# Ending a three-pass graph kernel: the last banks take two groups at once, the last unit two column halves

## The chip, the cores and the metric

One core of one Trainium2 chip. The metric is device time in microseconds of one execution, the median of three runs.

## What is computed

With x of 4096 x 128 and a dense matrix adj of 4096 x 4096, cut to what matters:

```python
x_spec = einsum('nk,nc->kc', adj, x)                      # first product
out    = einsum('nk,kc->nc', adj, exp(-evals*t)[:, None] * x_spec)   # second
x = layernorm(x + out)
d = adj.sum(axis=1) ** -0.5
h = (d[:, None] * adj * d[None, :]) @ x                   # third product
return layernorm(x + h @ W.T + b)
```

## The kernel before, in words

Each product streams adj once (64 MB) in 64 units of 128 x 2048 elements. A unit of the second and third product holds, for one group of four 128-row tiles of the nodes (8 groups) and one PSUM bank of 512 output nodes (8 banks), the 512 x 512 block of adj that joins them. Products keep nearly full float32 precision by splitting: ScalarE rounds a unit to `high` (`split_high`, L187), VectorE subtracts to get `low` (`split_low`, L421), and TensorE does four products of 512 columns each of high with the low part of the weights (L335), high with high (L338) and low with high (L344). The weights (`stat_high`, `stat_low`) are the nodes of the group, split likewise; two sets are held.

All orders are written out by hand, engine by engine; semaphores count. Units are numbered 0 to 63 within the third product and run group by group, in each group bank by bank, so all eight banks are finished by the last group, units 56 to 63. Raw buffers are 10 deep, high 6, low 5: ScalarE's split of unit u waits for unit u - 6 to be done, VectorE's for unit u - 5. SP loads raw units in the same order.

For each finished bank the third product has a tail. ScalarE evacuates the bank (`evacuate`, L210). TensorE multiplies the four tiles by W (`weigh`, L361, eight instructions), placed between the products of the next unit before its L344, back into the same bank. VectorE adds it to the nodes scaled by d (`add_layer`, four L473), then for the bank before computes the shift (`scales`, L455), then the statistics of this bank (`row_stats`, L446, L449, L451). GpSimd raises var_eps to the power -1/2 (rstd, L405). ScalarE normalises four rows of 128 x 128 (`finish`, `normalise`, L227) and SP stores 256 KB (L168). VectorE's queue has all 64 splits first and the eight rounds behind them:

```python
            for k in range(BANKS):
                add_layer(k)
                if k:
                    scales(GROUPS + k - 1)
                row_stats(GROUPS + k)
            scales(NORMS - 1)
```

ScalarE evacuates banks 0 to 7, with two splits in between, and normalises bank k - 4 behind the evacuation of bank k, banks 4 to 7 at the end.

Of the kernel before, what the change touches and what calls it, by code (L numbers as in the profile page):

```python
# [5 lines left out]
def spectral_gcn_kernel(  # L6
# [9 lines left out]
):  # L16

# [30 lines left out]
    EPS = 1e-5  # L48

    ctx = ExitStack()  # L50
    with ctx:
# [62 lines left out]
        rstd_ready = sem("rstd_ready")  # L114
        scales_ready = sem("scales_ready")
# [18 lines left out]
        def _(sp):  # L134
# [4 lines left out]
            def load(u):  # L139
# [3 lines left out]
                if pas == 0:  # L143
                    tile, h = divmod(s, HALVES)
                    source = adj[tile * P:(tile + 1) * P, h * UNIT:(h + 1) * UNIT]
                else:
                    source = adj_t[s * P:(s + 1) * P, :]
# [17 lines left out]
            for k in range(BANKS):  # L165
# [3 lines left out]
            sp.wait_ge(stored, 16 * BANKS)  # L169

        @block.scalar
        def _(act):
# [27 lines left out]
            def evacuate(c):  # L200
                pas, k = divmod(c, BANKS)
                if pas > 0:
                    act.wait_ge(products_done, pas * PASS + LAST + k + 1)
# [6 lines left out]
                act.activation(evac[c % EVACS][:, :], psum[k][:, :], ACT.Copy).then_inc(evacuated, 1)  # L210

# [11 lines left out]
            def normalise(c):  # L223
                g = c % GROUPS
                for m in range(GROUP):
# [43 lines left out]
            for u in range(2 * PASS + HIGHS, 2 * PASS + LAST + HIGHS):  # L269
                split_high(u)  # L270
                g = (u - 2 * PASS) // BANKS + 1
                if g < GROUPS and u % BANKS == 6:
                    scale(g)
                if g < GROUPS and u % BANKS == 7:
                    normalise(g).then_inc(normed, 1)

            for k in range(BANKS):
                evacuate(2 * BANKS + k)
                if 2 * PASS + LAST + HIGHS + k < UNITS:
                    split_high(2 * PASS + LAST + HIGHS + k)  # L280
                if k >= 4:
                    finish(k - 4)
            for k in range(4, BANKS):
                finish(k)

        @block.tensor
        def _(pe):
# [35 lines left out]
            def bank_products(u, between=None):  # L323
                G, k = divmod(u, BANKS)
                pas, g = divmod(G, GROUPS)
# [20 lines left out]
                mm.then_inc(products_done, 1)  # L346

# [35 lines left out]
            for u in range(2 * PASS + 1, 2 * PASS + LAST):  # L383
                bank_products(u)

            pe.wait_ge(weights_loaded, 32)
            bank_products(2 * PASS + LAST)
            for k in range(1, BANKS):
                bank_products(2 * PASS + LAST + k, between=lambda: weigh(2 * BANKS + k - 1))
            weigh(3 * BANKS - 1)  # L390

        @block.gpsimd
        def _(pool):
# [9 lines left out]
            for c in range(NORMS):  # L403
                pool.wait_ge(var_ready, c + 1)
                pool.tensor_tensor(rstd[:, c, :], var_eps[:, c, :], minus_half[:, 0:GROUP], ALU.pow)\  # L405
                    .then_inc(rstd_ready, 1)

        @block.vector
        def _(dve):
# [33 lines left out]
            def row_stats(c):  # L443
                g = c % GROUPS
                for m in range(GROUP):
                    last = dve.bn_stats(stats[:, c, m, :], nodes[:, g * GROUP + m, :])  # L446
                step_done(last)
                for m in range(GROUP):
                    last = dve.bn_aggr(moments[:, c, m, :], stats[:, c, m, :])  # L449
                step_done(last)  # L450
                dve.tensor_scalar(var_eps[:, c, :], moments[:, c, :, 1], EPS, None, ALU.add).then_inc(var_ready, 1)  # L451
# [17 lines left out]
            def add_layer(k):  # L469
                dve.wait_ge(turned, 2 * BANKS + k + 1)  # L470
# [5 lines left out]
                step_done(last)  # L476
# [48 lines left out]
            for k in range(BANKS):  # L525
# [3 lines left out]
                if k == 0:  # L529
                    dve.wait_ge(bank_read, BANKS + 1)  # L530
                    row_stats(0)
# [4 lines left out]
                if k == 6:  # L536
                    dve.wait_ge(bank_read, BANKS + 2)
                    row_stats(1)
            dve.wait_ge(bank_read, 2 * BANKS)
            dve.wait_ge(weights_loaded, 32)  # L540
            for u in range(2 * PASS + LOWS, UNITS):
# [3 lines left out]
                if u % BANKS == 1 and 1 < g < GROUPS:  # L545
                    row_stats(g)
                if u % BANKS == (5 if g == 1 else 4) and g < GROUPS:
                    scales(g)
                if u % BANKS == 5:
                    add_bias(h)  # L550
                if u % BANKS == 7 and g < GROUPS:
                    stat_low_part(2 * GROUPS + g)

            dve.wait_ge(bias_added, GROUPS)
            for k in range(BANKS):
# [38 lines left out]
```

## Time and profile before

| | us |
|---|---|
| median of 3 runs (563.11 to 563.21) | 563.15 |
| the profiled execution | 563.05 |
| its span, first to last instruction | 561.2 |
| TensorE busy | 540.6 (96%) |
| VectorE busy | 496.2 (88%) |
| ScalarE busy | 434.7 (77%) |
| GpSimd busy | 40.2 (7%) |

A timeline row has the start, the time from the first start to the last end of a few like instructions that follow each other (xN), engine, line, operation, result and operands, and in brackets the idle time before with what ended it. PE is TensorE, DVE VectorE, ACT ScalarE, POOL GpSimd. Products are pipelined, so ends overlap starts by some tenths of a microsecond. The difference of 1.85 between time and span lies outside the traced instructions.

### The profile page before, as it was taken

What the parts mean: (1) busy time and instruction counts of PE and PEld (TensorE: products, weight loads), DVE (VectorE), ACT (ScalarE), POOL (GpSimd) and SP (SyncE); (2) the same over time, 40 slices, a digit from 0 to 9 for tenths busy, and PEclk for the clock granted to TensorE, in tenths of its full rate; (3) what the DMA queues carried; (4) which work ended last, traced back from release to release, by engine and by line L of the source; (5) the groups of instructions that cost most, each with busy time, mean ns of one, the idle gap of its engine ahead of it and who ended that gap; (6) DMA issues with size and microseconds to landing.
All of it is one profiled execution on the core that took longest, in us unless ns stands there. A gap on an engine that the chain in (4) does not pass through costs nothing.

```text
span 561.2 us, 6481 instructions
## 1 busy us (share of the span) xinstructions
PE 540.6 (96%) x2432; PEld 447.8 (80%) x2432; DVE 496.2 (88%) x455; ACT 434.7 (77%) x402; POOL 40.2 (7%) x24
## 2 busy tenths in 40 slices
PE   2999999999999999999999999999999999999992
PEld 2888888888888888888888888888888888888881
DVE  3889899899898899888888888998999999998795
ACT  4878777878887967777777777879888978878646
POOL 0000000000000000500000000222022021020022
PEclk9999999999999999999999999999999999999997
DMA  8999999999999999999999999989999999994013
GB/s 284 424 419 420 422 420 417 423 419 420 420 420 421 422 420 422 422 420 420 422 419 417 420 419 421 361 322 337 374 394 415 402 370 378 399 364 196 0 39 113
DMA packets 30847, 208.19 MB, mean 371 GB/s; under 512 B 3680, under 2 KB 3936, under 8 KB 5984
## 3 DMA queue, kind: packets, MB, share of 16 engines
q1 hardware_dynamic: 30240, 207.63, 91.3%
q8 instruction: 19, 0.31, 0.2%
q10 hardware_dynamic: 576, 0.15, 0.1%
q14 instruction: 12, 0.10, 0.1%
HBM read 205.67 MB, written 2.10 MB: 370 GB/s over the span
## 4 chain that ended last, share of the span: by engine, by line
PE 92%; DVE 2%; issue 1%; POOL 1%; DMA 1%; ACT 1%; POOLq 0%; ACTq 0%; SPq 0%; DVEq 0%
PE bank L344 20%; PE bank L338 20%; PE bank L335 20%; PE bank L298 10%; PE bank L301 10%; PE bank L305 10%; PE bank L353 1%; POOL rstd L405 1%; DMA raw<-in_adj_dram 1%; DVE stats L446 1%; DVE moments L449 0%; ACT high L184 0%; PE bank L316 0%; PE bank L317 0%; PE bank L320 0%
## 5 line engine op out<-in xcount | busy, mean ns | idle before, releaser
L421 DVE TENSOR_TENSOR low<-raw,high 128x2048 fp32r<-128x2048 f32 x192 | 436.6, 2289 | 48.4 <-PE bank L344 20.0
L187 ACT ACTIVATE high<-raw 128x2048 fp32r<-128x2048 f32 x128 | 243.2, 1915 | 61.3 <-PE bank L344 59.6
L184 ACT ACTIVATE high<-raw 128x2048 fp32r<-128x2048 f32 x64 | 122.9, 1921 | 36.4 <-DMA raw<-in_adj_dram 36.4
L344 PE MATMUL bank<-low,stat_high 128*128 128x512 f32 x512 | 138.4, 392 | 0.0
L335 PE MATMUL bank<-high,stat_low 128*128 128x512 f32 x512 | 137.2, 390 | 0.0
L338 PE MATMUL bank<-high,stat_high 128*128 128x512 f32 x512 | 136.9, 389 | 0.0
L338 PEld LDWEIGHTS bank<-high,stat_high 128*128 128x128 f32 x512 | 96.1, 188 | 20.1
L335 PEld LDWEIGHTS bank<-high,stat_low 128*128 128x128 f32 x512 | 95.9, 188 | 20.0
L344 PEld LDWEIGHTS bank<-low,stat_high 128*128 128x128 f32 x512 | 95.0, 188 | 18.9
L298 PE MATMUL bank<-high,stat_low 128*128 128x512 f32 x248 | 67.6, 395 | 10.1 <-ACT high L184 10.1
L301 PE MATMUL bank<-high,stat_high 128*128 128x512 f32 x248 | 67.1, 393 | 0.0
L305 PE MATMUL bank<-low,stat_high 128*128 128x512 f32 x248 | 67.1, 393 | 0.0
L298 PEld LDWEIGHTS bank<-high,stat_low 128*128 128x128 f32 x248 | 47.4, 191 | 20.0 <-issue 10.1
L305 PEld LDWEIGHTS bank<-low,stat_high 128*128 128x128 f32 x248 | 47.1, 190 | 9.9
L301 PEld LDWEIGHTS bank<-high,stat_high 128*128 128x128 f32 x248 | 47.1, 190 | 9.9
L405 POOL TENSOR_TENSOR rstd<-var_eps,minus_half 128x4 f32<-128x4 f32 x16 | 32.0, 1999 | 290.8 <-DVE var_eps L451 290.8
L210 ACT ACTIVATE evac<-bank 128x512 f32<-128x512 f32 x24 | 14.2, 596 | 18.6 <-PE bank L344 17.0
L227 ACT ACTIVATE nodes<-nodes,shift,rstd 128x128 f32<-128x128 f32 x64 | 25.9, 481 | 0.7 <-DVE shift L455 0.7
L402 POOL TENSOR_TENSOR row_pow<-row_safe,minus_half 128x32 f32<-128x32 f32 x1 | 7.4, 7419 | 225.1 <-DVE row_safe L519 225.1
L217 ACT ACTIVATE scaled<-nodes,d_shift,d_rstd 128x128 f32<-128x128 f32 x32 | 13.1, 481 | 3.0 <-DVE d_shift L460 3.0
L428 DVE TENSOR_TENSOR stat_low<-nodes,stat_high 128x512 fp32r<-128x512 f32 x16 | 10.9, 684 | 5.0 <-ACT stat_high L198 5.0
L446 DVE BATCH_NORM_STATS2 stats<-nodes 128x6 f32<-128x128 f32 x64 | 13.8, 279 | 0.1
(39 smaller groups left out, 123.9 us busy)
## 6 DMA issues: line engine op xcount, KB each, us to landing
raw<-in_adj_t_dram SPq DMA_DIRECT2D x128, 1024.0 KB, 8.4
raw<-in_adj_dram SPq DMA_DIRECT2D x64, 1024.0 KB, 21.2
nodes<-in_x_dram SPq DMA_DIRECT2D x8, 256.0 KB, 21.1
nodes<-in_x_dram SPq DMA_DIRECT2D x2, 1024.0 KB, 9.5
out_dram<-nodes SPq DMA_DIRECT2D x8, 256.0 KB, 2.1
w_t_sb<-in_w_t_dram ACTq DMA_DIRECT2D x1, 64.0 KB, 9.2
bias_row<-in_b_dram ACTq DMA_DIRECT2D x1, 64.0 KB, 10.3
evals_sb<-in_evals_dram ACTq DMA_DIRECT2D x1, 16.0 KB, 3.7
```

The lines of the kernel that those rows point to most:

```text
L184: act.activation(high[u % HIGHS][:, :], raw[u % RAWS][:, :], ACT.Copy, accum_out=row_parts[:, tile:tile + 1, h]).then_inc(high_ready, 1)
L187: act.activation(high[u % HIGHS][:, :], raw[u % RAWS][:, :], ACT.Copy).then_inc(high_ready, 1)
L227: last = act.activation(rows, rows, ACT.Identity, bias=shift[:, c, m:m + 1], scale=rstd[:, c, m:m + 1])
L298: pe.matmul(psum[h * HALF_BANKS + q][:, :], s_low, a_high[:, cols], start=(tile == 0), stop=False)
L301: pe.matmul(psum[h * HALF_BANKS + q][:, :], s_high, a_high[:, cols], start=False, stop=False)
L305: mm = pe.matmul(psum[h * HALF_BANKS + q][:, :], s_high, a_low[:, cols], start=False, stop=False)
L335: pe.matmul(psum[k][:, :], s_low[:, m, :], a_high[:, cols], start=(g == 0 and m == 0), stop=False)
L338: pe.matmul(psum[k][:, :], s_high[:, m, :], a_high[:, cols], start=False, stop=False)
L344: mm = pe.matmul(psum[k][:, :], s_high[:, m, :], a_low[:, cols], start=False, stop=(g == GROUPS - 1 and m == GROUP - 1))
L405: pool.tensor_tensor(rstd[:, c, :], var_eps[:, c, :], minus_half[:, 0:GROUP], ALU.pow)\
L421: dve.tensor_tensor(low[u % LOWS][:, :], raw[u % RAWS][:, :], high[u % HIGHS][:, :].bitcast(fp32), ALU.subtract).then_inc(low_ready, 1)
L446: last = dve.bn_stats(stats[:, c, m, :], nodes[:, g * GROUP + m, :])
```

## The change

In the third product the last two groups are interleaved: after groups 0 to 5 come group 6 and group 7 for banks 0 to 4 (units 48 to 52 and 53 to 57), then both groups for bank 5, for bank 6 and for bank 7 (units 58 to 63). Rows of adj are loaded in that order. Scaling, statistics and normalising of group 7 are issued one to two units earlier. VectorE does splits 59 to 63 one by one ahead of rounds 0 to 4 instead of all ahead of round 0. ScalarE's evacuations and normalisings stand at new places, given by the table `finish_at`.

The last unit is done in two halves of 256 columns. The first goes to bank 7; then ScalarE evacuates the whole bank. The second goes to the free bank 1, and VectorE adds it to the evacuated half (`close_second_half`). Tiles 0 and 1 of the last bank are weighed between the second half's products, tiles 2 and 3 after that addition; adds, statistics, rstd and shifts go two tiles at a time. Tile 31 is normalised by VectorE, tile 30 by ScalarE, and the last store is issued in two halves of 128 KB.

```diff
+    PAIRED = 3
+    HALF = GROUP // 2
+    HALF_BANK = BANK // 2
+    LAST_TILE = TILES - GROUP
+    LAST_BANKS = [0, 0, 2, 3]
+
+    order = [(g, k) for g in range(GROUPS - 2) for k in range(BANKS)]
+    order += [(g, k) for g in (GROUPS - 2, GROUPS - 1) for k in range(BANKS - PAIRED)]
+    order += [(g, k) for k in range(BANKS - PAIRED, BANKS) for g in (GROUPS - 2, GROUPS - 1)]
+    ends = [2 * PASS + order.index((GROUPS - 1, k)) for k in range(BANKS)]
+    ended_by = {u: k for k, u in enumerate(ends)}
...
+            for h in range(2):
+                if h == 0:
+                    sp.wait_ge(result_ready, BANKS)
+                else:
+                    sp.wait_ge(result_ready, BANKS + 1)
+                    sp.wait_ge(last_normed, 1)
+                first = LAST_TILE + h * HALF
+                sp.dma_start(out[:, first * C:(first + HALF) * C].rearrange("p (m c) -> p m c", m=HALF),
+                             nodes[:, first:first + HALF, :]).then_inc(stored, 16)
+            sp.wait_ge(stored, 16 * (BANKS + 1))
...
+            def evacuate_first_half():
+                act.wait_ge(half_done, 1)
+                act.wait_ge(turned, 3 * BANKS - EVACS)
+                act.activation(evac[(3 * BANKS - 1) % EVACS][:, :], psum[BANKS - 1][:, :], ACT.Copy)\
+                    .then_inc(half_evacuated, 1)
...
+                if u == 2 * PASS + LAST - 3:
+                    scale(GROUPS - 1)
+                if u == 2 * PASS + LAST - 2:
+                    normalise(GROUPS - 1).then_inc(normed, 1)
+
+            finish_at = {ends[4]: [0], ends[4] + 1: [1], ends[5] + 1: [2], ends[6]: [3, 4], ends[6] + 1: [5]}
+            for u in range(ends[0], UNITS - 1):
+                if u in ended_by:
+                    evacuate(2 * BANKS + ended_by[u])
+                if u + HIGHS < UNITS:
+                    split_high(u + HIGHS)
+                for k in finish_at.get(u, ()):
+                    finish(k)
+            evacuate_first_half()
+            finish(BANKS - 2)
+            act.wait_ge(half_scales, 1)
+            normalise(NORMS - 1, range(HALF)).then_inc(result_ready, 1)
+            act.wait_ge(half_scales, 2)
+            normalise(NORMS - 1, range(HALF, HALF + 1)).then_inc(result_ready, 1)
...
+            def half_products(h, between=None):
+                u, k, G = UNITS - 1, BANKS - 1, 3 * GROUPS - 1
+                s_high, s_low = stat_high[G % STATS], stat_low[G % STATS]
+                a_high, a_low = high[u % HIGHS], low[u % LOWS]
+                to = psum[1 if h else k][:, h * HALF_BANK:(h + 1) * HALF_BANK]
+                if h:
+                    pe.wait_ge(layer_added, 4)
+                pe.wait_ge(high_ready, u + 1)
+                for m in range(GROUP):
+                    cols = slice(m * BANK + h * HALF_BANK, m * BANK + (h + 1) * HALF_BANK)
+                    pe.matmul(to, s_low[:, m, :], a_high[:, cols], start=(h == 1 and m == 0), stop=False)
+                for m in range(GROUP):
+                    cols = slice(m * BANK + h * HALF_BANK, m * BANK + (h + 1) * HALF_BANK)
+                    pe.matmul(to, s_high[:, m, :], a_high[:, cols], start=False, stop=False)
+                if between:
+                    between()
+                pe.wait_ge(low_ready, u + 1)
+                for m in range(GROUP):
+                    cols = slice(m * BANK + h * HALF_BANK, m * BANK + (h + 1) * HALF_BANK)
+                    mm = pe.matmul(to, s_high[:, m, :], a_low[:, cols], start=False, stop=(m == GROUP - 1))
+                mm.then_inc(half_done, 1)
+
+            def weigh_tile(m):
+                cols = slice(m * P, (m + 1) * P)
+                return pe.matmul(psum[LAST_BANKS[m]][:, cols],
+                                 evac[(3 * BANKS - 1) % EVACS][:, cols], w_t_sb[:, :], start=True, stop=True)
+
+            def weigh_first_half():
+                pe.wait_ge(half_evacuated, 1)
+                for m in range(HALF):
+                    mm = weigh_tile(m)
+                mm.then_inc(tile_turned, 1)
...
+            for u in range(ends[0] + 1, UNITS - 1):
+                if u - 1 in ended_by:
+                    bank_products(u, between=lambda: weigh(2 * BANKS + ended_by[u - 1]))
+                else:
+                    bank_products(u)
+            half_products(0)
+            half_products(1, between=weigh_first_half)
+            pe.wait_ge(half_evacuated, 2)
+            for m in range(HALF, GROUP):
+                weigh_tile(m).then_inc(tile_turned, 1)
...
+            def layer(k):
+                dve.wait_ge(turned, 2 * BANKS + k + 1)
+                add_layer(k)
+                dve.wait_ge(layer_added, k + 1)
+                if k:
+                    scales(GROUPS + k - 1)
+                row_stats(GROUPS + k).then_inc(var_ready, 1)
+
+            def half_shift(h):
+                members = slice(h * HALF, (h + 1) * HALF)
+                dve.wait_ge(half_rstd, h + 1)
+                dve.scalar_tensor_tensor(out=shift[:, NORMS - 1, members], in0=moments[:, NORMS - 1, members, 0],
+                                         scalar=-1.0, in1=rstd[:, NORMS - 1, members], op0=ALU.mult, op1=ALU.mult)\
+                    .then_inc(half_scales, 1)
+
+            def close_second_half():
+                dve.wait_ge(half_evacuated, 1)
+                dve.wait_ge(half_done, 2)
+                rest = evac[(3 * BANKS - 1) % EVACS][:, HALF_BANK:BANK]
+                dve.tensor_tensor(rest, psum[1][:, HALF_BANK:BANK], rest, ALU.add).then_inc(half_evacuated, 1)
+
+            def add_last(m):
+                tile = LAST_TILE + m
+                return dve.scalar_tensor_tensor(out=nodes[:, tile, :], in0=group_tiles(psum[LAST_BANKS[m]][:, :])[:, m, :],
+                                                scalar=d_inv[:, tile:tile + 1], in1=nodes[:, tile, :],
+                                                op0=ALU.mult, op1=ALU.add)
...
-            for u in range(2 * PASS + LOWS, UNITS):
+            for u in range(2 * PASS + LOWS, ends[0] + LOWS + 1):
                 split_low(u)
...
+                if u == 2 * PASS + LAST - BANKS:
+                    row_stats(GROUPS - 1).then_inc(var_ready, 1)
...
+                if u == 2 * PASS + LAST - BANKS + 3:
+                    scales(GROUPS - 1)
...
+                    stat_low_part(3 * GROUPS - 1)
+            add_bias(GROUPS - 1)
 
             dve.wait_ge(bias_added, GROUPS)
-            for k in range(BANKS):
-                add_layer(k)
-                if k:
-                    scales(GROUPS + k - 1)
-                row_stats(GROUPS + k)
-            scales(NORMS - 1)
+            for k in range(BANKS - 1):
+                if ends[0] + LOWS + 1 + k < UNITS:
+                    split_low(ends[0] + LOWS + 1 + k)
+                layer(k)
+            dve.wait_ge(tile_turned, 1)
+            add_last(0)
+            add_last(1).then_inc(layer_added, 1)
+            scales(GROUPS + BANKS - 2)
+            close_second_half()
+            dve.wait_ge(layer_added, BANKS)
+            row_stats(NORMS - 1, 0, HALF).then_inc(half_var, 1)
+            for m in range(HALF, GROUP):
+                dve.wait_ge(tile_turned, m)
+                last = add_last(m)
+            last.then_inc(layer_added, 1)
+            dve.wait_ge(layer_added, BANKS + 1)
+            row_stats(NORMS - 1, HALF, GROUP).then_inc(half_var, 1)
+            half_shift(0)
+            half_shift(1)
+            dve.wait_ge(half_scales, 2)
+            tile = TILES - 1
+            dve.tensor_scalar(nodes[:, tile, :], nodes[:, tile, :], rstd[:, NORMS - 1, GROUP - 1:GROUP],
+                              shift[:, NORMS - 1, GROUP - 1:GROUP], ALU.mult, ALU.add).then_inc(last_normed, 1)
```

**VectorE, end of the third product.** L421 and L515 are the splits, L473 and L566 the adds, L466 and L560 the bias. Before:

```order
L421 TENSOR_TENSOR low<-raw,high 128x2048 [waits products_done,high_ready] x6
L466 TENSOR_TENSOR nodes<-nodes,bias_row 128x512 [waits normed]
L421 TENSOR_TENSOR low<-raw,high 128x2048 [waits products_done,high_ready] x2
L473 SCALAR_TENSOR_TENSOR nodes<-bank,d_inv,nodes 128x128 [waits turned,bias_added]
L473 SCALAR_TENSOR_TENSOR nodes<-bank,d_inv,nodes 128x128 x3
```

Now:

```order
L515 TENSOR_TENSOR low<-raw,high 128x2048 [waits products_done,high_ready] x5
L560 TENSOR_TENSOR nodes<-nodes,bias_row 128x512 [waits normed]
L515 TENSOR_TENSOR low<-raw,high 128x2048 [waits products_done,high_ready,bias_added]
L566 SCALAR_TENSOR_TENSOR nodes<-bank,d_inv,nodes 128x128 [waits turned]
L566 SCALAR_TENSOR_TENSOR nodes<-bank,d_inv,nodes 128x128 x3
L540 BN_STATS stats<-nodes 128x6 [waits layer_added]
```

The first round moved in front of the last four splits; the next four rounds follow one split each.

**ScalarE, its last instructions.** L210 is the evacuation before, L248 bank 7's now; L227 and L266 normalise. Before, around bank 7's evacuation:

```order
L227 ACTIVATE nodes<-nodes,shift,rstd 128x128 [waits scales_ready]
L227 ACTIVATE nodes<-nodes,shift,rstd 128x128 x3
L210 ACTIVATE evac<-bank 128x512 [waits turned,products_done]
L227 ACTIVATE nodes<-nodes,shift,rstd 128x128 [waits scales_ready]
L227 ACTIVATE nodes<-nodes,shift,rstd 128x128 x3
```

Now:

```order
L266 ACTIVATE nodes<-nodes,shift,rstd 128x128 [waits scales_ready]
L266 ACTIVATE nodes<-nodes,shift,rstd 128x128 x3
L248 ACTIVATE evac<-bank 128x512 [waits turned,half_done]
L266 ACTIVATE nodes<-nodes,shift,rstd 128x128 [waits scales_ready]
L266 ACTIVATE nodes<-nodes,shift,rstd 128x128 x3
L266 ACTIVATE nodes<-nodes,shift,rstd 128x128 [waits half_scales]
L266 ACTIVATE nodes<-nodes,shift,rstd 128x128
L266 ACTIVATE nodes<-nodes,shift,rstd 128x128 [waits half_scales]
```

In front of bank 7's evacuation stood bank 2's rows; now bank 5's stand there, and bank 6's alone follow it whole.

## Rows read from the trace of the kernel before

**Rows 1.** Timeline, 515 to 519 us (start, us, engine, line, idle before):
```profile
515.06 1.07 PE L344 MATMUL bank<-low,stat_high 128*128 128x512 f32 x4
...
517.78 1.07 PE L344 MATMUL bank<-low,stat_high 128*128 128x512 f32 x4
...
518.95 2.29 DVE L421 TENSOR_TENSOR low<-raw,high 128x2048 fp32r<-128x2048 f32 x1 [0.33 <-PE bank L344]
```

**Rows 2.** The same timeline, last products of units 57 and 58:
```profile
526.75 1.17 PE L344 MATMUL bank<-low,stat_high 128*128 128x512 f32 x4
...
530.37 1.17 PE L344 MATMUL bank<-low,stat_high 128*128 128x512 f32 x4
```

**Rows 3.** The same timeline, VectorE's last split and rounds 0 and 1:
```profile
531.65 2.29 DVE L421 TENSOR_TENSOR low<-raw,high 128x2048 fp32r<-128x2048 f32 x1 [1.33 <-PE bank L344]
...
533.86 1.12 DVE L473 SCALAR_TENSOR_TENSOR nodes<-bank,d_inv,nodes 128x128 f32<-128x128 f32 x4
...
536.41 1.12 DVE L473 SCALAR_TENSOR_TENSOR nodes<-bank,d_inv,nodes 128x128 f32<-128x128 f32 x4
...
537.70 0.16 DVE L455 SCALAR_TENSOR_TENSOR shift<-moments,rstd 128x4 f32<-128x4 f32 x1 [0.17 <-POOL rstd L405]
537.78 0.86 DVE L446 BATCH_NORM_STATS2 stats<-nodes 128x6 f32<-128x128 f32 x4
...
539.17 1.12 DVE L473 SCALAR_TENSOR_TENSOR nodes<-bank,d_inv,nodes 128x128 f32<-128x128 f32 x4
```

**Rows 4.** The same timeline, bank 7 from its evacuation to its normalised rows:
```profile
549.71 0.60 ACT L210 ACTIVATE evac<-bank 128x512 f32<-128x512 f32 x1 [1.50 <-PE bank L344]
...
550.36 1.16 PE L361 MATMUL bank<-w_t_sb,evac 128*128 128x128 f32 x8 [0.69 <-ACT evac L210]
...
552.97 1.12 DVE L473 SCALAR_TENSOR_TENSOR nodes<-bank,d_inv,nodes 128x128 f32<-128x128 f32 x4
...
555.65 0.17 DVE L451 TENSOR_SCALAR var_eps<-moments 128x4 f32<-128x4 f32 x1
555.90 1.01 POOL L405 TENSOR_TENSOR rstd<-var_eps,minus_half 128x4 f32<-128x4 f32 x1 [1.75 <-DVE var_eps L451]
556.94 0.16 DVE L455 SCALAR_TENSOR_TENSOR shift<-moments,rstd 128x4 f32<-128x4 f32 x1 [1.12 <-POOL rstd L405]
557.14 1.65 ACT L227 ACTIVATE nodes<-nodes,shift,rstd 128x128 f32<-128x128 f32 x4 [0.69 <-DVE shift L455]
```

**Rows 5.** Busy time by stretch (from:to, length, then each engine's; PEclk, DMA share, GB/s):
```profile
555.00:562.00 7.00, 0.00 (x0) 0.00 (x0) 0.92 (x8) 3.10 (x8) 1.01 (x1) 0.52 0.30 112
```

**Rows 6.** Groups by line and shape (busy us, mean ns | idle before):
```profile
L227 ACT ACTIVATE nodes<-nodes,shift,rstd 128x128 f32<-128x128 f32 x64 | 25.9, 481 | 0.7 <-DVE shift L455 0.7
...
L441 DVE TENSOR_TENSOR nodes<-bank,nodes 128x512 f32<-128x512 f32 x8 | 5.5, 683 | 0.0
```

**Rows 7.** Rstd: line L405 (ns min/median/max), then its first, as the timeline has it:
```profile
L405 POOL TENSOR_TENSOR rstd<-var_eps,minus_half x16: 1007/1998/2994, 350.6 to 555.9; 128x4 f32<-128x4 f32 x16
...
350.62 2.99 POOL L405 TENSOR_TENSOR rstd<-var_eps,minus_half 128x4 f32<-128x4 f32 x1 [116.53 <-DVE var_eps L451]
...
353.65 0.16 DVE L455 SCALAR_TENSOR_TENSOR shift<-moments,rstd 128x4 f32<-128x4 f32 x1 [0.30 <-POOL rstd L405]
```

**Rows 8.** Line L168, the eight stores:
```profile
DMA to landing us min/median/max: 2.0/2.1/2.4
```

**Rows 9.** TensorE's first products in the timeline; busy time by stretch after its last:
```profile
10.09 2.04 PE L298 MATMUL bank<-high,stat_low 128*128 128x512 f32 x4 [10.09 <-ACT high L184]
...
553.00:555.00 2.00, 0.00 (x0) 0.00 (x0) 1.83 (x10) 2.00 (x6) 1.01 (x1) 1.00 0.55 206
555.00:557.00 2.00, 0.00 (x0) 0.00 (x0) 0.81 (x8) 1.45 (x4) 1.01 (x1) 0.58 0.35 131
```

**Rows 10.** Costliest groups on the page, the 32-column power:
```profile
L402 POOL TENSOR_TENSOR row_pow<-row_safe,minus_half 128x32 f32<-128x32 f32 x1 | 7.4, 7419 | 225.1 <-DVE row_safe L519 225.1
```

More of the change, by code:

```diff
@@ L146, in load @@
                 else:
-                    source = adj_t[s * P:(s + 1) * P, :]
+                    row = s if pas == 1 else order[s][0] * BANKS + order[s][1]
+                    source = adj_t[row * P:(row + 1) * P, :]
                 sp.dma_start(raw[u % RAWS][:, :], source).then_inc(raw_loaded[u % RAWS], 16)
@@ L221, in scale, with normalise @@
                 stat_high_part(2 * GROUPS + g)
-            def normalise(c):
+            def normalise(c, members=range(GROUP)):
                 g = c % GROUPS
-                for m in range(GROUP):
+                for m in members:
                     rows = nodes[:, g * GROUP + m, :]
@@ L382, in _ @@
             bank_products(2 * PASS, between=lambda: turn(2 * BANKS - 1))
-            for u in range(2 * PASS + 1, 2 * PASS + LAST):
+            for u in range(2 * PASS + 1, ends[0] + 1):
                 bank_products(u)
             pe.wait_ge(weights_loaded, 32)
[L387 to L390, printed above, removed]
+            for u in range(ends[0] + 1, UNITS - 1):
[8 more added lines that the diff above has]
+                weigh_tile(m).then_inc(tile_turned, 1)
         @block.gpsimd
@@ L402, in _ @@
             pool.tensor_tensor(row_pow[:, :], row_safe[:, :], minus_half[:, :], ALU.pow).then_inc(row_pow_ready, 1)
-            for c in range(NORMS):
+            for c in range(NORMS - 1):
                 pool.wait_ge(var_ready, c + 1)
@@ L406, in _ @@
                     .then_inc(rstd_ready, 1)
+            for h in range(2):
+                pool.wait_ge(half_var, h + 1)
+                members = slice(h * HALF, (h + 1) * HALF)
+                pool.tensor_tensor(rstd[:, NORMS - 1, members], var_eps[:, NORMS - 1, members], minus_half[:, 0:HALF],
+                                   ALU.pow).then_inc(half_rstd, 1)
         @block.vector
@@ L441, in add_residual, with row_stats @@
                 dve.tensor_tensor(rows, group_tiles(psum[k][:, :]), rows, ALU.add).then_inc(bank_read, 1)
-            def row_stats(c):
+            def row_stats(c, first=0, end=GROUP):
                 g = c % GROUPS
-                for m in range(GROUP):
+                for m in range(first, end):
                     last = dve.bn_stats(stats[:, c, m, :], nodes[:, g * GROUP + m, :])
                 step_done(last)
-                for m in range(GROUP):
+                for m in range(first, end):
                     last = dve.bn_aggr(moments[:, c, m, :], stats[:, c, m, :])
                 step_done(last)
-                dve.tensor_scalar(var_eps[:, c, :], moments[:, c, :, 1], EPS, None, ALU.add).then_inc(var_ready, 1)
+                return dve.tensor_scalar(var_eps[:, c, first:end], moments[:, c, first:end, 1], EPS, None, ALU.add)
             def scales(c):
@@ L530, in _ @@
                     dve.wait_ge(bank_read, BANKS + 1)
-                    row_stats(0)
+                    row_stats(0).then_inc(var_ready, 1)
                 if k == 1:
```

53 lines of the change are left out of this document (28 added, 25 removed).

## The prediction

> **What bounds the kernel now.** I read the share of busy time first, then the timeline of the last 45 us, then single rows of it. Times below are microseconds from the start of the span; a unit is one of the 64 steps of the third product, numbered 0 to 63, and round k is VectorE's work on bank k after the product (four adds, the shift of the bank before, statistics, var_eps).
>
> Until 550 TensorE has no gap: unit 53 ends at 515.06 + 1.07 = 516.13 and unit 54 at 518.85, so a unit is 2.72 [rows 1]. With a bank's four weighing products inside, it is 530.37 - 526.75 = 3.62 [rows 2]. VectorE's last split starts at 531.65 and only then does round 0 begin, at 533.86; a round is 536.41 - 533.86 = 2.55 without a shift and 539.17 - 536.41 = 2.76 with one [rows 3]. Eight rounds back to back take 2.55 + 7 x 2.76 = 21.87 and end at 555.73. TensorE's last weighing product ends at 550.36 + 1.16 = 551.52, but round 7 starts only at 552.97 [rows 4]: the last wait of this stage is for VectorE, by 1.45. After its statistics come GpSimd's rstd, the shift and ScalarE's four rows, done at 558.79, then the last store [rows 4]. From 555 TensorE is idle and VectorE is busy 0.92 of 7 us [rows 5]: a chain, not an engine at its limit.
>
> **The change, part by part.**
>
> *Order of units.* No product is added up to unit 62. Banks 0 to 4 end with units 53 to 57 instead of 56 to 60; banks 5, 6, 7 with 59, 61, 63. Units 54 to 58, 60 and 62 carry a bank's weighing (seven, as before), 59 and 61 none. Unit 62 ends at 516.13 + 7 x 3.62 + 2 x 2.72 = 546.91. Scaling, statistics and normalising of group 7 move one to two units earlier; they are covered by the units 48 to 52, 5 x 2.72 = 13.6 long, before unit 53 needs the new weights. If that cover failed TensorE would wait before unit 53. The permuted rows are loaded by the same number of transfers in the same queue order; I cost them at nothing.
>
> *VectorE's rounds between splits.* A split followed by a round costs 533.86 - 531.65 = 2.21 [rows 3]. Split 59 may start when unit 54, now 3.62 long, is done: 516.13 + 3.62 + 0.10 = 519.85 (0.10 is what split 59 waits past 518.85 today [rows 1]). Bias addition 7 fits before it: split 58 runs 516.23 to 518.52, the addition takes 0.68 like another pass over 128x512 [rows 6]. Then five splits and seven rounds without a gap: 519.85 + 5 x 2.21 + 2.55 + 6 x 2.76 = 550.01. Every split is early for TensorE: split 63 ends near 541.8, TensorE wants it after 547. So VectorE, not TensorE, again ends last before bank 7.
>
> *GpSimd's rstd beside a split.* In the tail it took 1.01; in the second product, with a split behind the statistics, 2.99, and the shift waited 0.30 [rows 4, 7]. Four of the rounds are now like that. rstd starts 0.25 after var_eps [rows 4] and would be there 0.25 + 2.99 + 0.04 = 3.28 after it; the shift in the next round comes 0.08 + 2.21 + 1.29 = 3.58 after it (1.29 is 537.70 - 536.41 [rows 3]). Hidden by 0.30, so nothing. Below it lies a gain: if the 0.17 before a shift [rows 3] is rstd's doing, four times 0.14 go, 0.56.
>
> *ScalarE's order.* Here lies the wait that replaces the old one. ScalarE normalises bank 5 before it evacuates bank 7, and bank 5's shift is written in round 6. Round 6 starts at 550.01 - 2.76 = 547.25, its shift ends 1.29 + 0.16 later, 548.70. Four rows start 0.04 on and occupy ScalarE 4 x 0.39 = 1.56 (pitch from 1.65 for four, 0.48 for one [rows 4, 6]): the evacuation runs 550.30 to 550.90. The first column half was ready far earlier: 12 products of 256 columns take between 0.11 (the pitch of a weighing product, 8 in 3.62 - 2.72 = 0.90 [rows 2]) and 0.23 each (512 columns), so half 0 ends at 548.3 to 549.6 and is hidden either way. The next eight products end at 549.1 to 551.4. I take 0.11, a rate at which the trace shows products and their weight loads pass; then TensorE waits 1.8 for the evacuation. At 0.23 it is late by 0.5.
>
> *The split last unit.* TensorE starts weighing 0.05 after the evacuation (550.31 to 550.36 today [rows 4]), at 550.95. Two tiles: four products, between half and the whole of 1.16; I take 0.71 (1.16 less four pitches of 0.11), as the pitch is what repeats. Visible 0.10 later: adds from 551.76. Two adds 0.56 (half of 1.12), shift 0.08, then the new add of 128x256 from a bank, between half and the whole of 0.68 [rows 6]; I take 0.42, nearer half. It ends at 552.82 if the last four half products are done by 552.4: 550.95 + 4 x 0.11 + 4 x 0.11 and a tail of 0.2 is 552.0. At 0.23 throughout they end at 551.4 + 0.45 + 0.9 + 0.2 = 553.0, so the bound of this part adds 0.6. Weighing tiles 2 and 3 ends by 553.6 and hides behind VectorE's statistics of tiles 0 and 1: for four tiles they take 539.17 - 537.78 = 1.39 [rows 3], for two between 0.70 and that; I take 0.85, near half because the same instructions repeat. From 553.67 two adds 0.56 and 0.03 to the statistics, those again 0.85 less the 0.08 from var_eps's start to the round's end (555.65 to 555.73): 555.03. GpSimd 0.25 + 1.01, shift 0.03 + 0.16, ScalarE's one row 0.04 + 0.48: **557.00** against 558.79. VectorE's row of tile 31 (one pass of 128, no longer than two adds' 0.56) runs beside it. ScalarE's own load there, bank 6's rows 552.5 to 554.1 and two rows from 555.2, fits.
>
> *Halved last stores.* Stores of 256 KB land in 2.0 to 2.4 [rows 8]. No smaller one is shown; I take the same, with 0.4 as the bound of the gain. The Trainium skill, DMA: Bandwidth & Descriptors, section on the anatomy of one DMA, says that a fixed 2.0 us, mostly the receipt, does not scale with size (fitted there on another kind of queue). The rows agree with such a floor; by its rate, as an estimate, 128 KB less is 0.3 less, and the sum would end at 561.1 rather than 561.4.
>
> Sum: 557.00 - 558.79 = -1.79, all of it taken from the chain after the last split. The profiled execution took 563.05, the median of the runs is 563.15, 0.10 more: 563.05 - 1.79 + 0.10 = 561.36, say **561.4**.
>
> **The rivals.** *TensorE sets the end.* If ScalarE were free when half 0 is done, evacuation would end at 549.0 and the adds would start when round 6 ends, 550.01 rather than 551.76: 1.75 more, 559.6. Against it stands the order of the program itself; it needs round 6 to be earlier by that much, which five splits at 2.21 forbid. 4%.
>
> *The clock.* TensorE now waits up to 1.8 in the last unit. At the start, after 10 us without work, four products took 2.04 [rows 9] instead of 1.07 [rows 1]. At half speed the weighing of two tiles costs 0.45 more, the half products and tiles 2 and 3, partly hidden, 0.45 more: the gain shrinks to 0.9, 562.4. Against it: TensorE stands still from 551.52, the granted clock reads 1.00 up to 555 and 0.58 in 555 to 557 [rows 9], so a stand of 2 us left it alone. The Trainium skill, TensorE: Matmul & The Clock Gate, Part 1, has the low clock as the default that activity lifts; by that rule the wait is the risk named here, and the trace agrees for the long pause only. 8%.
>
> *Dearer hand-overs.* From round 6's shift to the end the new chain hands over six times between engines, for which I take 0.03 to 0.25 from rows 1 and 4. Against these rows, the waiting instructions are new, several with two waits, like the shift with its 0.17. If each costs 0.13 more, 0.8 goes: 562.1. 10%.
>
> *Slower: rstd holds the rounds.* If rstd beside a split takes more than 2.99 + 0.30 = 3.29, VectorE waits in four rounds, since the same queue carries the next splits and layers. The gain of 1.8 is gone at 3.29 + 0.45 = 3.74 each, and it is over 0.2% slower above 4.0; at 5.0 it costs 4 x 1.71 = 6.8: 568.1. For it: the same power over 32 columns took 7.42 [rows 10]. Against it: of the sixteen rstd none took more than 2.99 [rows 7], among them eight beside splits. 5%.
>
> *The change does nothing*, because a term I cost at nothing (group 7's earlier work, the new order of loads) stalls unit 53 by about as much: 563.1, 3%.
>
> **How the numbers follow.** Forecast 70%. Its own range: from 561.4, 0.56 (shift gaps) and 0.4 (store) below, and above 0.6 (half products), 0.3 (statistics nearer whole) or 0.4 (hand-overs), not all at once: 560.3 to 562.1. To hold 8 in 10 the range takes in the clock case: 560.3 to 562.4. A measurement tells 0.2%, 1.13 us, from no change: faster is below 562.02. Faster: forecast 70 less 3 for its upper edge, the TensorE case 4, half of crossings 5: 76%. Same: 3 + 8 + 5 + 3 = 19%. Slower 5%.
>
> **What would show it.** Right: splits 59 to 63 at a pitch of about 4.97 (2.21 + 2.76), rounds 5 and 6 at 2.76, ScalarE's idle before bank 7's evacuation ended by VectorE's shift and not by TensorE, TensorE waiting on that evacuation for over 1 us, a normalising end near 557. Wrong: an rstd above 3.3, a wait of TensorE on splits, half products well above 0.23, granted clock under 1.00 before 553, a gap before unit 53.

## The result, and the profile after

The changed kernel takes 560.09 us (median of 5 runs, 559.52 to 560.37) against 563.11 (5 runs, 562.44 to 563.21): ratio 0.9947, 95% interval 0.9933 to 0.9962. It is faster, by 3.0 rather than the 1.8 forecast, and 0.2 below the stated range.

The timeline of the changed kernel, from unit 53 to the last row (start, us, engine, line, idle before); the first row answers to [rows 1], the next eight to [rows 3, 7], the rest to [rows 4]:

```profile
514.40 1.07 PE L394 MATMUL bank<-low,stat_high 128*128 128x512 f32 x4
...
519.23 2.29 DVE L515 TENSOR_TENSOR low<-raw,high 128x2048 fp32r<-128x2048 f32 x1 [0.76 <-PE bank L394]
...
521.44 1.12 DVE L566 SCALAR_TENSOR_TENSOR nodes<-bank,d_inv,nodes 128x128 f32<-128x128 f32 x4
...
524.00 2.29 DVE L515 TENSOR_TENSOR low<-raw,high 128x2048 fp32r<-128x2048 f32 x1
...
524.17 2.99 POOL L494 TENSOR_TENSOR rstd<-var_eps,minus_half 128x4 f32<-128x4 f32 x1 [27.89 <-DVE var_eps L545]
...
526.21 1.12 DVE L566 SCALAR_TENSOR_TENSOR nodes<-bank,d_inv,nodes 128x128 f32<-128x128 f32 x4
...
527.36 0.16 DVE L549 SCALAR_TENSOR_TENSOR shift<-moments,rstd 128x4 f32<-128x4 f32 x1
...
533.84 1.01 POOL L494 TENSOR_TENSOR rstd<-var_eps,minus_half 128x4 f32<-128x4 f32 x1 [1.84 <-DVE var_eps L545]
...
534.04 2.29 DVE L515 TENSOR_TENSOR low<-raw,high 128x2048 fp32r<-128x2048 f32 x1 [0.28 <-issue]
...
547.57 0.64 PE L408 MATMUL bank<-high,stat_low 128*128 128x256 f32 x4
...
547.97 1.65 ACT L266 ACTIVATE nodes<-nodes,shift,rstd 128x128 f32<-128x128 f32 x4 [1.11 <-DVE shift L549]
548.05 0.64 PE L411 MATMUL bank<-high,stat_high 128*128 128x256 f32 x4
...
549.16 0.17 DVE L545 TENSOR_SCALAR var_eps<-moments 128x4 f32<-128x4 f32 x1
...
549.52 0.57 ACT L248 ACTIVATE evac<-bank 128x512 f32<-128x512 f32 x1
...
550.14 0.71 PE L422 MATMUL bank<-w_t_sb,evac 128*128 128x128 f32 x4 [1.46 <-ACT evac L248]
...
550.89 0.61 DVE L594 SCALAR_TENSOR_TENSOR nodes<-bank,d_inv,nodes 128x128 f32<-128x128 f32 x2 [1.56 <-PE bank L422]
...
551.49 0.42 DVE L590 TENSOR_TENSOR evac<-bank,evac 128x256 f32<-128x256 f32 x1
...
551.82 0.47 DVE L540 BATCH_NORM_STATS2 stats<-nodes 128x6 f32<-128x128 f32 x2
...
551.96 0.82 PE L422 MATMUL bank<-w_t_sb,evac 128*128 128x128 f32 x4 [0.64 <-DVE evac L590]
...
552.69 0.60 DVE L594 SCALAR_TENSOR_TENSOR nodes<-bank,d_inv,nodes 128x128 f32<-128x128 f32 x2
...
554.13 0.17 DVE L545 TENSOR_SCALAR var_eps<-moments 128x2 f32<-128x2 f32 x1
...
554.38 0.70 POOL L499 TENSOR_TENSOR rstd<-var_eps,minus_half 128x2 f32<-128x2 f32 x1 [0.82 <-DVE var_eps L545]
554.40 1.40 ACT L266 ACTIVATE nodes<-nodes,shift,rstd 128x128 f32<-128x128 f32 x3 [1.15 <-DVE shift L582]
```

Unit 53 ends at 514.40 + 1.07 = 515.47, so 0.66 of the 3.2 between the two spans (561.2 and 558.0) is there before the new order begins. From unit 53 to the last row it takes 555.80 - 515.47 = 40.33 against 558.79 - 516.13 = 42.66, and to the end of the span 42.53 against 45.07. **The change itself takes 2.54 off**, and 2.52 in the repeat a0. ScalarE's rows of bank 5, started by VectorE's shift, stand ahead of the evacuation as forecast, and TensorE waits 1.46 for it.

As executions differ by a microsecond before unit 53, I set the profiles side by side from there. All ends of unit 53 are read as above; the tail is the span's end less that. Spans are read to a tenth, so a tail is good to 0.05. Each tail is of one profile.

| kernel | median (runs) | unit 53 ends | tail |
|---|---|---|---|
| before | 563.11 (5) | 516.13 | 45.07 |
| changed | 560.09 (5) | 515.47 | 42.53 |
| a0, the same again | 559.83 (5) | 515.35 | 42.55 |
| e1, bank 5's rows late | 559.03 (5) | 515.43 | 41.57 |
| e2, last unit whole | 561.62 (11) | 515.78 | 44.02 |
| e3, old order, two rounds early | 561.62 (11) | 515.60 | 44.30 |
| e4, splits first | 567.61 (4) | 515.67 | 51.33 |
| e5, one last store | 560.17 (5) | 516.05 | 42.75 |
| e6, e1 + round ahead of split | 557.83 (5) | 515.10 | 40.90 |
| e7, e1 + shift late | 558.41 (5) | 515.21 | 40.89 |
| e8, e7 + early products | 557.95 (5) | 516.02 | 40.88 |
| e9, e7 in the old order | 559.97 (5) | 516.09 | 42.41 |
| e10, e6 + shift late | 558.74 (5) | 515.74 | 40.86 |

The kernel before ran beside each group: 562.71 (a0 to e3), 562.32 (e5 to e8), 562.56 (e4, e9, e10).

### The profile page after: what moved, and what is told of

It is laid out like the page before. It is cut to its first block, busy times and chain, and to the rows that moved or that the text cites. A ratio compares the mean times of both kernels' runs of the same rounds, so it can differ in the third digit from the quotient of the medians.

```text
span 558.0 us, 6512 instructions
## 1 busy us (share of the span) xinstructions
PE 540.2 (97%) x2444; PEld 447.6 (80%) x2444; DVE 497.2 (89%) x459; ACT 434.4 (78%) x401; POOL 46.5 (8%) x25
## 4 chain that ended last, share of the span: by engine, by line
PE 90%; DVE 3%; DMA 2%; ACT 1%; issue 1%; POOL 0%; SPq 0%; POOLq 0%; ACTq 0%; DVEq 0%
PE bank L394 20%; PE bank L385 20%; PE bank L388 20%; PE bank L354 10%; PE bank L350 10%; PE bank L347 10%; DMA raw<-in_adj_dram 2%; DVE low L515 1%; PE bank L436 1%; DVE stats L540 1%; DVE nodes L566 1%; PE bank L444 0%; ACT high L218 0%; POOL rstd L494 0%; ACT high L215 0%
## 5 line engine op out<-in xcount | busy, mean ns | idle before, releaser
L515 DVE TENSOR_TENSOR low<-raw,high 128x2048 fp32r<-128x2048 f32 x192 | 436.8, 2289 | 45.3 <-ACT high L215 19.8
L494 POOL TENSOR_TENSOR rstd<-var_eps,minus_half 128x4 f32<-128x4 f32 x15 | 36.9, 2460 | 280.1 <-DVE var_eps L545 280.1
L266 ACT ACTIVATE nodes<-nodes,shift,rstd 128x128 f32<-128x128 f32 x63 | 25.9, 483 | 4.8 <-DVE shift L549 3.6
```

The costliest lines, as they stand in the source:

```text
L266: last = act.activation(rows, rows, ACT.Identity, bias=shift[:, c, m:m + 1], scale=rstd[:, c, m:m + 1])
L515: dve.tensor_tensor(low[u % LOWS][:, :], raw[u % RAWS][:, :], high[u % HIGHS][:, :].bitcast(fp32), ALU.subtract).then_inc(low_ready, 1)
```

## The experiments

My theory: the old end was VectorE's rounds behind its last split; the new one is the same rounds, then ScalarE's rows of bank 5, then the last bank two tiles at a time. The rivals were that banks ending earlier are the gain, and that TensorE's halves set the end.

**a0: the changed kernel again.**

> The changed kernel once more, beside the experiments. In its first profile 0.66 of the 3.2 us between the two spans was there before the third product's new order began: TensorE's products at the start ran at a pitch of 0.43 only up to 13.2 us instead of 16.2. Theory A (the start differs from run to run, whatever the kernel): the pitch changes at another time in this profile, anywhere between 11 and 18, and unit 53 of the third product ends earlier or later with it, by up to 1 us against the first profile's 515.47; the median stays at 560.1 within 0.5. Theory B (the change itself moved the start): the pitch changes at 13.2 again within 0.3 and unit 53 ends at 515.5 within 0.1.

Median 559.83, ratio 0.9953 (0.994 to 0.9965), tail 42.55, that of the first profile of the changed kernel within 0.02. The pitch (the time from one product's start to the next) rose to its full rate after 8 slow products, at 13.5, and unit 53 ended at 515.35: that one profile fits both theories. The others decide: with the same start of the program the full pitch came between about 13 and 16 in different profiles. Unit 53 ended at 515.10 to 516.05 with the new order of units and at 515.60 to 516.13 with the old one, so the two overlap: the start is not the change's.

**e1: the wait on ScalarE.**

```diff
-            finish_at = {ends[4]: [0], ends[4] + 1: [1], ends[5] + 1: [2], ends[6]: [3, 4], ends[6] + 1: [5]}
+            finish_at = {ends[4]: [0], ends[4] + 1: [1], ends[5] + 1: [2], ends[6]: [3, 4]}
...
             evacuate_first_half()
+            finish(BANKS - 3)
             finish(BANKS - 2)
```

> ScalarE normalises bank 5 behind bank 7's evacuation instead of ahead of it. Theory A (the end hangs on VectorE's rounds, then ScalarE's rows of bank 5, then the evacuation): half 0 is done at 547.7 in the first profile's times, the evacuation then runs 547.8 to 548.4 instead of 549.5 to 550.1, the adds of tiles 0 and 1 start when round 6 ends, near 549.3 instead of 550.9, and everything behind is 1.6 earlier: 558.5. Rival B (TensorE's two halves and their hand-overs set the end): under 0.4 us gained, 559.7 to 560.1. Rival C (bank 5's and 6's rows now crowd ScalarE behind the evacuation and delay tile 30): 560.1 or more.

The adds came forward as said, the end only 0.96 (tail). VectorE's timeline in this run, behind round 6:

```profile
549.19 0.60 DVE L595 SCALAR_TENSOR_TENSOR nodes<-bank,d_inv,nodes 128x128 f32<-128x128 f32 x2
549.36 1.01 POOL L495 TENSOR_TENSOR rstd<-var_eps,minus_half 128x4 f32<-128x4 f32 x1 [1.75 <-DVE var_eps L546]
550.40 0.16 DVE L550 SCALAR_TENSOR_TENSOR shift<-moments,rstd 128x4 f32<-128x4 f32 x1 [0.61 <-POOL rstd L495]
550.48 0.42 DVE L591 TENSOR_TENSOR evac<-bank,evac 128x256 f32<-128x256 f32 x1
```

The adds start at 549.19, when round 6 ends, instead of 550.89. So the theory's link holds; but bank 6's shift, ahead of the closing addition in VectorE's queue, now waits 0.61 for its rstd. My 558.5 had left that wait out.

**e7: that wait moved.** The edit stands on top of e1's.

```diff
-            scales(GROUPS + BANKS - 2)
             close_second_half()
             dve.wait_ge(layer_added, BANKS)
             row_stats(NORMS - 1, 0, HALF).then_inc(half_var, 1)
+            scales(GROUPS + BANKS - 2)
```

> Like the run with bank 5's rows behind the evacuation, and VectorE does bank 6's shift behind the statistics of tiles 0 and 1 instead of ahead of the addition that closes the second half. Theory A (in that run VectorE stood 0.61 at this shift, waiting for its rstd, with the closing addition queued behind it): the closing addition starts near 549.75 instead of 550.48 in that profile's times, all behind it is 0.7 earlier: 558.3. Rival B (the half products or ScalarE's later rows of bank 6 take its place): 558.8 to 559.3.

558.41, tail 0.68 shorter than e1's: theory A. The two waits together are 1.64.

**e6: rounds ahead of the splits.** In the loop over k, `layer(k)` moves ahead of `split_low`.

> Like the run with bank 5's rows behind the evacuation, and VectorE does round k ahead of split 59 + k instead of behind it, for rounds 0 to 4, which fills the 0.76 that it idled before split 59. Theory A (TensorE's first half now decides when the adds of tiles 0 and 1 start, VectorE's rounds no longer do): rounds end 0.7 earlier, the adds start within 0.1 of before, but bank 6's shift no longer waits 0.61 for its rstd ahead of the last addition, so the end comes 0.6 earlier: 558.4. Rival B (VectorE's rounds still decide): the adds start 0.7 earlier too, and the end comes 0.7 to 1.3 earlier: 557.7 to 558.3, told from A by the start of the adds. Rival C (split 63, now later behind round 4, or TensorE's splits late): slower than 559.0.

557.83, ratio 0.9922 (0.9908 to 0.9935), tail 40.90, 1.63 shorter than the changed kernel's and 0.67 shorter than e1's: faster than both kernels. Its timeline:

```profile
548.80 0.61 DVE L595 SCALAR_TENSOR_TENSOR nodes<-bank,d_inv,nodes 128x128 f32<-128x128 f32 x2 [1.04 <-PE bank L423]
549.33 0.15 DVE L550 SCALAR_TENSOR_TENSOR shift<-moments,rstd 128x4 f32<-128x4 f32 x1
549.40 0.42 DVE L591 TENSOR_TENSOR evac<-bank,evac 128x256 f32<-128x256 f32 x1
```

The shift no longer waits, and VectorE stands 1.04 for TensorE. From unit 53 the adds start at 548.80 - 515.10 = 33.70, against 549.19 - 515.43 = 33.76 in e1. The median alone would fit B's range; the start of the adds tells them apart: A, TensorE is the bound now.

**e10: e6 and e7 together.**

> VectorE's rounds ahead of the splits and bank 6's shift moved, both on top of bank 5's rows behind the evacuation. Theory A (each of the two removed the same wait of 0.61 for rstd, and behind it stands TensorE's first half): no more than 0.1 better than the rounds alone: 557.7 to 557.9. Rival B (they add up): 557.2 or less.

The tail is 40.86, 0.04 less than e6's: A. The median, 558.74, is outside what I expected of A, and 0.9 above e6's. It was measured in another group, and unit 53 ends 0.64 later in its profile; over 5 runs I can't rank it against e6 by medians.

**e2: the halves undone.** The last unit is one `bank_products`, followed by `weigh`, a whole round, one rstd, four rows and one store.

> The last unit is one piece of 512 columns again, with one evacuation, one weighing, a round of four tiles, rstd over four columns and one store; the order of units and VectorE's rounds between splits stay. Theory A (what the two halves buy is the work behind the last evacuation, two tiles at a time): weighing eight instructions 0.45 more, a round of 2.68 to var_eps, rstd 1.0, four rows 1.65: normalised at 557.2 instead of 555.8 in the first profile's times, the store 0.2 longer, 561.7. Rival B (the gain comes from banks ending earlier and hardly from the halves): within 0.4 of 560.1.

561.62, tail 1.49 longer: A. Without the halves the changed kernel loses 1.49 of its 2.54.

**e3: only the rounds, in the old order.**

```diff
-            for u in range(2 * PASS + LOWS, UNITS):
+            for u in range(2 * PASS + LOWS, UNITS - 2):
...
                 row_stats(GROUPS + k)
+                if k < 2:
+                    split_low(UNITS - 2 + k)
```

> The kernel before with one thing changed: VectorE does round 0 ahead of split 62 and round 1 ahead of split 63. Units stay in the old order, the last unit is whole. Theory A (the old end is VectorE's eight rounds behind its last split, so starting them between the splits is what counts): rounds 0 and 1 fill idle stretches of 0.7 and 1.3 before these splits, round 7 starts when the last weighing is done, at 551.6 instead of 552.97, and the kernel gains 1.35: 561.8. Rival B (without the new order of units the banks end too late for it): within 0.4 of 563.1. Rival C (TensorE then waits for split 63): slower than 563.1.

561.62, ratio 0.9984 (0.9975 to 0.9993); the tail is 0.77 shorter. VectorE's last shift and ScalarE's rows in its timeline:

```profile
549.68 7.79 ACT L227 ACTIVATE nodes<-nodes,shift,rstd 128x128 f32<-128x128 f32 x20
...
554.87 0.16 DVE L455 SCALAR_TENSOR_TENSOR shift<-moments,rstd 128x4 f32<-128x4 f32 x1 [1.12 <-POOL rstd L405]
```

The shift comes 556.94 - 516.13 - (554.87 - 515.60) = 1.54 earlier, but ScalarE, with five banks' rows behind the last evacuation, ends at 557.47, not 1.65 after the shift. Half of VectorE's gain ends in ScalarE's queue: theory A holds for VectorE's chain, but it forecast 1.35 for the end.

**e4: the new order without the rounds between splits.** The five splits stand in a loop of their own ahead of round 0.

> The changed kernel with VectorE's splits 59 to 63 all ahead of round 0 again, the new order of units, the halves and ScalarE's order kept. Theory A (the new order of units brings nothing by itself, it is the rounds between the splits that move the end): split 63 waits for unit 58, done at 533.6 in the first profile's times, seven rounds then start at 535.9 instead of being spread from 521.4 on, round 6 ends near 555 instead of 549.2, and ScalarE, which now waits for shifts ahead of bank 5's and 6's evacuations, holds TensorE up as well: 5 to 7 slower than the changed kernel, 565 to 567, slower than before. Rival B (banks that end earlier are the gain): within 1 of 560.

567.61, ratio 1.0094 (1.008 to 1.0108): without rounds between the splits, the new order of units with the halves and this order of ScalarE is slower than before. The median is 0.6 beyond my 567. The profile is of the longest of the four executions (568.76), so a tail of 51.33 may be up to 1 us more than a median execution has. TensorE and ScalarE in it:

```profile
537.26 1.07 PE L388 MATMUL bank<-high,stat_high 128*128 128x512 f32 x4
...
540.16 1.65 ACT L266 ACTIVATE nodes<-nodes,shift,rstd 128x128 f32<-128x128 f32 x4 [7.55 <-DVE shift L549]
...
542.91 1.65 ACT L266 ACTIVATE nodes<-nodes,shift,rstd 128x128 f32<-128x128 f32 x4 [1.11 <-DVE shift L549]
...
545.10 2.08 PE L444 MATMUL bank<-w_t_sb,evac 128*128 128x128 f32 x8 [6.76 <-ACT evac L243]
...
546.82 2.05 PE L394 MATMUL bank<-low,stat_high 128*128 128x512 f32 x4
...
551.68 1.09 PE L394 MATMUL bank<-low,stat_high 128*128 128x512 f32 x4
```

and busy time by stretch (from:to, length, PE, PEld, DVE, ACT, POOL, the granted clock PEclk, DMA share, GB/s):

```profile
545.00:550.00 5.00, 4.90 (x16) 4.23 (x17) 4.52 (x28) 1.69 (x5) 1.49 (x3) 0.50 0.28 107
550.00:552.00 2.00, 2.00 (x8) 1.59 (x7) 1.80 (x10) 0.00 (x0) 0.89 (x1) 0.70 0.00 0
552.00:554.00 2.00, 2.00 (x11) 1.62 (x10) 0.53 (x5) 1.19 (x3) 1.01 (x1) 1.00 0.00 0
```

ScalarE waits for bank 0's and then bank 1's shift ahead of bank 5's evacuation, TensorE stands 6.76, and its products then take twice as long, at half clock (PEclk 0.50), until 551. How much of the loss would go with another order of ScalarE was not tried.

**e9: the halves in the old order.**

```diff
-    PAIRED = 3
+    PAIRED = 0
...
+            finish_at = {ends[4]: [0, 1], ends[5]: [2, 3], ends[6]: [4]}
...
-            half_products(0)
+            half_products(0, between=lambda: weigh(3 * BANKS - 2))
```

> The run with bank 5's rows behind the evacuation and bank 6's shift moved, with units in the old order: PAIRED is 0, ScalarE's rows of banks 0 and 1 follow bank 4's evacuation, 2 and 3 bank 5's, 4 bank 6's, and bank 6 is weighed inside the first half. Theory A (the new order of units is worth what bank 6 ends earlier by, as the rounds after it are VectorE's last): bank 6 is weighed at 547.6, round 6 starts near 547.9 instead of 546.4 and ends near 550.6, everything behind is 1.4 later than with the new order: 559.8. Rival B (the order of units is worth nothing once rounds stand between splits): within 0.4 of 558.4. Rival C (the halves need it: without it 561 or more).

559.97, tail 42.41, 1.52 longer than e7's: A's time, but not A's reason. TensorE and VectorE at round 6 in this run:

```profile
546.80 1.16 PE L445 MATMUL bank<-w_t_sb,evac 128*128 128x128 f32 x8
...
548.57 0.17 DVE L546 TENSOR_SCALAR var_eps<-moments 128x4 f32<-128x4 f32 x1
...
548.65 1.12 DVE L567 SCALAR_TENSOR_TENSOR nodes<-bank,d_inv,nodes 128x128 f32<-128x128 f32 x4
```

Bank 6 is weighed by 547.96, and round 6 starts 0.69 later, right behind round 5's var_eps and with no wait: what holds it is VectorE's own queue, in which six rounds of banks 1 to 6 now stand behind split 63 instead of three. The new order helps because more banks end early enough for a round between splits. With rounds between splits and both waits mended, it is worth 1.5. As it stands, the changed kernel (42.53) gives that back in the two waits of 1.64: the old order with the halves and without these waits gets as far.

**e5: one last store.** SP waits for both signals and stores tiles 28 to 31 at once.

> The changed kernel with one last store of 256 KB after tile 31, instead of two of 128 KB. Theory A (a smaller store lands sooner: the two of 128 KB took 1.8 us to landing in the first profile, those of 256 KB 2.0 to 2.5): 0.2 to 0.5 slower than the changed kernel, 560.1 to 560.5. Rival B (landing does not depend on the size): within 0.1 of it, which these runs can hardly tell, with a landing of 1.8 to 2.0 in the trace.

The median, 560.17, decides nothing; the tail is 0.22 longer than the changed kernel's, the lower end of theory A. The stores in the changed kernel (the first two lines) and in this run (the third), with their size and the median from issue to landing:

```profile
out_dram<-nodes SPq DMA_DIRECT2D x7, 256.0 KB, 2.0
out_dram<-nodes SPq DMA_DIRECT2D x2, 128.0 KB, 1.8
...
out_dram<-nodes SPq DMA_DIRECT2D x8, 256.0 KB, 2.1
```

**e8: TensorE busy early.**

```diff
+            for _ in range(20):
+                pe.matmul(psum[7][:, 0:P], identity[:, :], identity[:, :], start=True, stop=True)
             for u in range(PASS - HALVES):
```

> Like the run with bank 6's shift moved, and TensorE does 20 products of the identity with itself (into a bank that is overwritten later) before its first unit, while it waits 8 us for data. Theory A (the spread between executions, 1 to 1.7 us, and 0.5 of the measured gain come from when TensorE's products reach their full pitch at the start): the first products run at a pitch of 0.23 from 10.1 on, unit 53 of the third product ends within 0.3 of 515.4, the spread over the runs falls to 0.6 or less and the median by 0.2 to 0.5: 557.9. Rival B (the first loads set this spread, not TensorE): spread as before and median within 0.2 of the run without them. Rival C (the extra products run into the first unit): slower by 0.5 or more.

Median 557.95, spread 0.94 (557.77 to 558.71) against 1.10 in e7. The median fell by 0.46, as A had it, but against the kernel before the two runs are alike, 0.9925 and 0.9926; the spread stayed, and unit 53 ended at 516.02: not theory A. The profile is of the longest of the five. Full pitch from the start did not make its start early; the timeline of its first 20 us:

```profile
10.10 1.16 PE L348 MATMUL bank<-high,stat_low 128*128 128x512 f32 x4 [2.05 <-ACT high L215]
...
15.63 1.91 ACT L215 ACTIVATE high<-raw 128x2048 fp32r<-128x2048 f32 x1 [2.84 <-DMA raw<-in_adj_dram]
...
17.78 1.17 PE L348 MATMUL bank<-high,stat_low 128*128 128x512 f32 x4 [1.41 <-ACT high L215]
```

The third unit's data came at 15.6 (14.67 in the kernel before), and TensorE waited for it. So two things set the start: the slow pitch in some profiles, the third load in others. How much each has in the medians stays open.

## Why the prediction was wrong

**Right: where the end hangs.** Rounds between splits were to end 550.01 - 516.13 = 33.88 after unit 53; they end 549.24 - 515.47 = 33.77 after it. The evacuation was to start 34.17 after it; it started 34.05 after. Half products pass at 0.12 (548.05 - 547.57 over four), near the 0.11 taken; the closing addition took 0.42 as taken; statistics of two tiles 552.69 - 551.82 = 0.87 against 0.85. TensorE's wait, forecast at 1.8, was 1.46, as the eight half products before it ended 0.25 later than taken (548.69 - 515.47 = 33.22 after unit 53 against 549.1 - 516.13 = 32.97) and the evacuation earlier. That the wait on ScalarE replaced the old one is shown by e1.

**Wrong: three terms of the sum.** From unit 53 to the last row I had 557.00 - 516.13 = 40.87; it was 40.33, 0.54 less.
- "GpSimd 0.25 + 1.01" for the last rstd: over two columns it took 0.70. I carried the row of four columns over and gave it no bound. 0.31.
- The 0.17 before a shift was rstd's doing: where a split lies between, the shift follows the adds by 0.03 (526.21 + 1.12 to 527.36). I had this 0.56 as a bound only. Much of it was lost again ahead of split 62, which started 0.45 behind the start of var_eps (533.59) instead of 0.08, 0.28 of it idle time that no semaphore ended; the net is 0.11.
- What is left, 0.12, is in small hand-overs, such as TensorE to VectorE 0.04 (550.85 to 550.89) instead of 0.10.

"Halved last stores ... I take the same": they landed in 1.8, and the span ends 2.20 behind the last row instead of 2.41; e5 gives 0.22 back. The Trainium skill, DMA: Bandwidth & Descriptors, section on the anatomy of one DMA, gives by its rate an estimate of 0.3 for 128 KB less, which these runs nearly bear out; its fixed 2.0, fitted there on another kind of queue, they do not, as a whole store of 128 KB landed in 1.8. With 0.54 and these 0.21 the forecast sum of 1.79 becomes 2.54.

**Wrong: the base of the sum.** "563.05 - 1.79 + 0.10" took the first 516 us as the same in every execution, and the range had no term for them. They differ by up to 1.0 between profiles, and by 0.66 between the two first ones. With the terms above put right the sum would have been 563.05 - 2.54 + 0.10 = 560.61, inside the range; the other 0.5 down to 560.09 is, by subtraction, this base. So the range lacked a term of up to 1.0 for it, either way. Which start an execution gets was not controlled in any run.

**The rivals.** The clock: the granted clock read 1.00 through the wait of 1.46, as argued, and the next eight products passed at full pitch. But a sign that I had named did come, a granted clock under 1.00 before 553 (stretches as in e4):

```profile
549.00:550.20 1.20, 0.06 (x1) 0.06 (x1) 0.29 (x3) 1.09 (x3) 0.79 (x1) 1.00 0.00 0
550.20:552.70 2.50, 1.86 (x12) 1.45 (x12) 1.74 (x10) 1.10 (x3) 0.22 (x1) 0.94 0.28 105
552.70:554.00 1.30, 0.08 (x1) 0.00 (x0) 1.23 (x7) 0.55 (x2) 0.70 (x1) 0.50 0.00 0
```

By then TensorE had stood a second time, for 0.64, and the weighing of tiles 2 and 3 took 0.82; in a0, where the clock still read 1.00, it took 0.71. It cost nothing, as VectorE's adds come right behind var_eps (552.61 to 552.69) in this profile, and as soon (552.47 to 552.55) in a0. e4's stand of 6.76 did lower the clock and did cost. Stands between 1.46 and 6.76 ahead of dense work were not measured.

Rstd beside splits: three times 2.99 and not four, hidden as costed; the one of round 2, which started 0.20 before split 62 did, took 1.01. TensorE setting the end: not in the changed kernel, but in e6, at the 1.6 that this rival had priced at 1.75. Three of my figures are 0.1 off their own terms: 562.4 for 562.3, 568.1 for 568.2, and 560.3 for 560.4 at the range's lower edge. None changes the account.

## What to carry to other kernels

When work is interleaved with the last steps of a pipeline, follow each in-order queue past the moved work: here a reordering that is worth 1.5 in the right company (e9), and slower than before without the rounds between splits (e4), was cancelled by two waits of one instruction standing ahead of another that did not need it (e1, e7). A tail is best compared from a common event late in the program, not from its start, and a small operation with half the columns deserves its own bound.

## What the runs showed of the hardware that I had not expected

- GpSimd's power took 0.70 for 2 columns and 1.01 for 4, so columns count even in so small an operation. Beside VectorE's split of two on-chip operands (2.29) the time goes with the order of starts: with the split's start 0.17 ahead, as at 524.00, 4 columns took 2.99; with it 0.20 behind, as at 534.04, they took 1.01. The split took 2.29 either way.
- After a stand of 6.76 TensorE ran at half clock for 6 us of dense work (e4: four products 2.05, 1.09 after 551); right after 1.46 it did not.
- VectorE stood 0.26 to 0.28 ahead of split 62 in both profiles of the changed kernel, and in e1, e2, e5, e7 and e8, with nothing released to it; with the rounds ahead of the splits (e6, e10) it did not. What it waited for was not tried.
